# Two layer norms' rows written by ScalarE, with a scale and a shift per row, in an attention and expert block

### What does this kernel compute?

```python
def _layernorm(x, axis=-1, eps=1e-05):
    m = jnp.mean(x, axis=axis, keepdims=True)
    v = jnp.var(x, axis=axis, keepdims=True)
    return (x - m) / jnp.sqrt(v + eps)

x = x + _layernorm(attention(_layernorm(x)))        # 16 heads of 16, rotary, causal softmax, W_o
x = x + _layernorm(experts(_layernorm(x)))          # 16 experts, 4 per row; a shared expert; its own residual
```

### What does the change do?

VectorE makes shift = -mean x rstd for all four tiles in one small operation, and ScalarE writes the rows as Identity(scale x row + shift), with scale and shift per row. ScalarE's part of step LNR comes at the same place in the plan as VectorE's did, and so does its part of LNC; in the first sequence its copies of the weights follow its rows.

```diff
+        shift1 = place("shift1", [P, NT])
+        shift2 = place("shift2", [P, NT])
...
             def norm_rows(s):
+
                 dve.wait_ge(s_pow1, s + 1)
-                for t in range(NT):
-                    dve.tensor_scalar(x_ln[:, t, :], x_ln[:, t, :], mv1[:, t, 0:1], rstd1[:, t:t + 1],
-                                      ALU.subtract, ALU.mult).then_inc(s_xn, 1)
+                dve.scalar_tensor_tensor(shift1[:, :], mv1[:, :, 0], -1.0, rstd1[:, :], ALU.mult, ALU.mult).then_inc(s_sh1, 1)
...
             def xn2_rows(s):
                 dve.wait_ge(s_lnr, 2 * s + 2)
-                if s >= 2:
-                    dve.wait_ge(s_sc[s % 2], 256 * (s // 2))
-                for t in range(NT):
-                    dve.tensor_scalar(xr[:, s % 2, t, 0:D], x1[:, t, :], mv2[:, t, 0:1], rstd2[:, t:t + 1],
-                                      ALU.subtract, ALU.mult).then_inc(s_xn2, 1)
+                dve.scalar_tensor_tensor(shift2[:, :], mv2[:, :, 0], -1.0, rstd2[:, :], ALU.mult, ALU.mult).then_inc(s_sh2, 1)
...
-                elif kind == "LNR" and n == 0:
-                    act_e.wait_ge(s_small, 16)
-                    copy(w_hi[:, :], stage[:, C_O:C_GATE], s_whi)
-                    copy(w_gate[:, :, 0, :], stage[:, C_GATE:].rearrange("p (k e) -> p k e", k=KD), s_whi)
+                elif kind == "LNR":
+                    act_e.wait_ge(s_sh1, n + 1)
+                    for t in range(NT):
+                        act_e.activation(x_ln[:, t, :], x_ln[:, t, :], ACT.Identity, bias=shift1[:, t:t + 1],
+                                         scale=rstd1[:, t:t + 1]).then_inc(s_xn, 1)
+                    if n == 0:
+                        act_e.wait_ge(s_small, 16)
+                        copy(w_hi[:, :], stage[:, C_O:C_GATE], s_whi)
+                        copy(w_gate[:, :, 0, :], stage[:, C_GATE:].rearrange("p (k e) -> p k e", k=KD), s_whi)
+                elif kind == "LNC":
+                    act_e.wait_ge(s_sh2, n + 1)
+                    if n >= 2:
+                        act_e.wait_ge(s_sc[n % 2], 256 * (n // 2))
+                    for t in range(NT):
+                        act_e.activation(xr[:, n % 2, t, 0:D], x1[:, t, :], ACT.Identity, bias=shift2[:, t:t + 1],
+                                         scale=rstd2[:, t:t + 1]).then_inc(s_xn2, 1)
```

More of the change, by code:

```diff
@@ L380, in block_kernel @@
         s_pow1 = sem("rstd1_ready")
+        s_sh1 = sem("shift1_ready")
+        s_sh2 = sem("shift2_ready")
         s_xn = sem("xn_ready")
```

### Where does the old version spend its time?

How to read it: one execution, slowest core, us unless ns; L and a number is a source line. 1 busy time by engine, 2 the same in 40 slices (tenths; PEclk the granted TensorE clock), 3 DMA queues, 4 the chain that set the end, 5 groups by cost and what they waited for, 6 DMA issues and landing times.

```text
span 1100.6 us, 20602 instructions
## 1 busy us (share of the span) xinstructions
PE 864.0 (79%) x6580; PEld 625.0 (57%) x6580; DVE 662.3 (60%) x1906; ACT 447.1 (41%) x756; POOL 429.6 (39%) x416
## 2 busy tenths in 40 slices
PE   4359698897897897897975887859977799888863
PEld 3236375564664664664643545747865688767621
DVE  4477569777677677678566674444632233777633
ACT  2115454544444444444432555325533355433400
POOL 4322112134325325326213225374555556555610
PEclk9669899987887896887987999888998999988877
DMA  3675726226317317227384302542545567988653
GB/s 135 152 207 121 225 55 173 69 59 201 94 44 215 94 41 219 85 45 202 91 304 141 97 27 96 154 153 88 172 148 161 172 173 225 345 271 301 239 219 120
DMA packets 89175, 168.72 MB, mean 153 GB/s; under 512 B 14704, under 2 KB 56688, under 8 KB 88816
## 3 DMA queue, kind: packets, MB, share of 16 engines
q1 hardware_dynamic: 75248, 128.85, 40.1%
q0 software_dynamic: 13824, 38.55, 9.3%
HBM read 90.15 MB, written 76.68 MB: 152 GB/s over the span
## 4 chain that ended last, share of the span: by engine, by line
PE 39%; DVE 26%; issue 11%; DMA 9%; SPq 8%; ACT 4%; POOL 2%; another core or an unknown queue 1%; DVEq 0%; ACTq 0%; POOLq 0%
DVE nmax L780 8%; PE ring L1479 5%; PE ring L1258 4%; PE ring L1336 4%; PE ring L1259 4%; PE ring L1260 4%; DMA xg<-sorted_rows 3%; PE ring L1327 3%; PE ring L1302 2%; PE ring L1500 2%; DMA ykt<-expert_rows 2%; PE ring L1321 2%; SPq L591 2%; SPq L592 2%; PE ring L1379 2%
## 5 line engine op out<-in xcount | busy, mean ns | idle before, releaser
L780 DVE TENSOR_REDUCE nmax<-ring 128x2 f32<-128x1024 f32 (+3 forms) x256 | 200.7, 817 | 95.2 <-PE ring L1309 86.1
L1188 ACT ACTIVATE prob<-ring 128x1024 f32<-128x1024 f32 (+1 forms) x192 | 168.0, 881 | 213.5 <-PE ring L1327 195.5
L698 POOL DMA_INDIRECT expert_rows<-ys,dest x160 | 156.4, 978 | 136.3 <-ACT ys L1142 81.5
L690 POOL DMA_INDIRECT sorted_rows<-xr,idx_all x128 | 127.3, 995 | 82.0 <-DVE xr L939 48.9
L1479 PE MATMUL ring<-we,xh 128*128 x640 | 159.3, 394 | 0.0
L1479 PEld LDWEIGHTS ring<-we,xh 128*128 128x128 f32 x640 | 121.0, 199 | 14.2
L1002 DVE SCALAR_TENSOR_TENSOR sl<-sl,got,ring 128x128 f32<-128x128 f32 x160 | 48.3, 343 | 124.0 <-ACT sl L1240 76.1
L1302 PE MATMUL ring<-k_st,q_st 48*128 48x512 f32 (+3 forms) x512 | 86.7, 378 | 30.2 <-ACT prob L1188 16.7
L1336 PE MATMUL ring<-prob,v_sb 128*32 128x512 f32 (+3 forms) x1024 | 103.6, 505 | 4.1 <-ACT prob L1188 4.1
L668 POOL TENSOR_TENSOR rot<-rot 128x512 f32<-128x512 f32 x16 | 20.4, 1277 | 203.6 <-DVE rot L772 203.6
L1327 PE MATMUL ring<-q_st,k_st 50*128 50x384 f32 (+3 forms) x512 | 94.1, 406 | 0.0
(11 more groups left out here) (194 smaller groups left out, 1687.0 us busy)
## 6 DMA issues: line engine op xcount, KB each, us to landing
xg<-sorted_rows SPq DMA_DIRECT2D x160, 134.0 KB
parts<-part SPq DMA_DIRECT2D x32, 512.0 KB
ykt<-expert_rows SPq DMA_DIRECT2D x16, 1024.0 KB
k_st<-parts SPq DMA_DIRECT2D x64, 128.0 KB
q_st<-parts SPq DMA_DIRECT2D x64, 128.0 KB
we<-w_exp SPq DMA_DIRECT2D x1, 6144.0 KB, 20.0
sorted_rows<-zeros SPq DMA_DIRECT2D x2, 2144.0 KB, 10.9
sorted_rows<-zeros SPq DMA_DIRECT2D x32, 134.0 KB
```

What stands on the lines that cost most here:

```text
L690: pool.indirect_dma_start(out=xs[group_of(s)], out_offset=bass.IndirectOffsetOnAxis(ap=idx_all[:, s, t, k:k + 1], axis=0), in_=xr[:, s % 2 ...
L698: pool.indirect_dma_start(out=yk, out_offset=bass.IndirectOffsetOnAxis(ap=dest[:, j % 8, b:b + 1], axis=0), in_=ys[:, j % NYS, b, :], in_o ...
L780: dve.tensor_reduce(nmax[:, Q % 2, :, pp, qb], slot[:, :, col:col + (qb + 1) * P], AX.X, ALU.max, negate=True).then_inc(s_max, 1)
L1188: act_e.activation(prob[:, u % 2, 2 * half:2 * half + 2, 0:width], slot[:, :, 0:width], ACT.Exp, scale=SCALE).then_inc(s_exp, 1)
```

### What were the times without the change?

| | |
|---|---|
| median of 3 runs | 1101.77 us (1095.97 to 1105.91) |
| the profiled execution | 1102.48 us, span 1100.6 us |
| busy TensorE / VectorE / ScalarE / GpSimd | 864.0 / 662.3 / 447.1 / 429.6 us |
| shares of the chain that ended last | TensorE 39%, VectorE 26%, issue 11%, DMA 9%, ScalarE 4% |

### Faster or slower?

The kernel now needs 0.93% more time.

The kernel became slower: 1111.8 us median with the change (33 runs) against 1099.9 us before (33 runs), ratio 1.0093, 95% interval 1.0072 to 1.0113. By the ratio about 10 us were lost, where the forecast (1090 from 1101.8) had 12 gained.

A forecast was written before the change was run, and what follows sets the result against it. TensorE and VectorE, holding each other up through the score buffers, were taken to bound attention at about 83 us per sequence. 1101.8 - 12 - 3 + 3 gave about 1090 us, 8 times in 10 between 1072 and 1105.

The forecast's parts named there:

- VectorE and TensorE bound the attention, and ScalarE has slack: Attention stage: TensorE busy 70 and VectorE 60 of every 83 us make the period; ScalarE, at 37, has slack.
- the disturbed pass of the experts' norm would go: Experts' norm: 4.24 us on VectorE beside GpSimd's subtraction gives way to shorter work, saving 2.4 us in five sequences, 12 us.
- a pass costs ScalarE 385 ns: Both norms: 64 added ScalarE activations, each 385 ns by the nearest 128x256 row, 25 us in all.
- the input's norm would bring 3 us: Input's norm: VectorE gives 1.6 us per sequence to idle ScalarE; TensorE at 84% takes most away, leaving 3 us gained.
- held exponentials take 3 back: Attention: ScalarE's passes stand ahead of exponentials that TensorE waits for, 7.8 us in two sequences; about 3 us lost.
- The way to the other side: ScalarE's in-order passes make TensorE stand 1.6 us at each of 16 places, about 1127 us; slower by over 1%: 0.10.
- no table would be loaded more often: ScalarE: the added activations were expected to cause no more table loads.

### Why was the prediction wrong?

**The main cause.** ScalarE works in order, and the change put the input norm's four passes, with the wait for their shift, ahead of two exponentials of the running attention. At one such place ScalarE stands 1.62 us for the shift and writes for 2.07 us, and TensorE, which needs the exponentials, has a gap of 2.73 us that was not there before. At the five places of this kind TensorE's gaps sum to 13.1 us, where before it had 5.2 us of others there. With those four passes put behind the two exponentials in five of the eight sequences, and nothing else touched, the whole change took 1101.5 us against 1101.1 us of the kernel before (ratio 0.9998, 0.9964 to 1.0031); as made, it has the ratio 1.0093 (1.0072 to 1.0113). The gaps at these places went from 13.1 us to 0.7. The same edit to a kernel with the input's norm alone on ScalarE brought it from 1.0139 (1.0070 to 1.0208) to 0.9986 (0.9947 to 1.0025). Each of these ratios is to the kernel before in the same session, but not all sessions were on one chip.

**That VectorE and TensorE bound the attention, and ScalarE has slack: right in the sums, and misleading.** ScalarE was busy 37 of 83 us per sequence. But slack in the sum is not slack at each place: of the 213.5 us that ScalarE stood idle ahead of exponentials before, 195.5 ended with TensorE's scores, and TensorE stands in its turn for the exponentials. With the input norm's passes behind two exponentials the same work found room at no cost.

**That the disturbed pass of the experts' norm would go: this is the step that failed first.** The forecast put about 0.2 us on VectorE in the place of 4.24 us, and took 2.4 us per sequence in five sequences, 12 in all, from it. (The 4.24 us stood in four sequences, and 2.5 us in a fifth; so the sum was somewhat large even by its own terms.) The new tiny operation was held just as the first of the large passes had been: 3.02 us for 128x4, until 0.03 us after GpSimd's two subtractions had ended, where the first large pass took 3.16 us. VectorE's record of either begins 0.49 us before the first subtraction's; why it was not over by then, when it takes 0.15 us alone, is not shown. Then ScalarE's 2.07 us came behind it in series, and the transposes began 6.7 us after VectorE reached the step instead of 5.4. With the experts' norm alone on ScalarE the kernel took 1096.9 us against 1094.3 us, ratio 1.0045 (1.0015 to 1.0075): a small loss in place of a gain of 12 us. The page SBUF — State Buffer of the Trainium skill says (two separate sides) that VectorE and GpSimd share a pair of ports which whoever starts first holds for the whole instruction, and that a VectorE operation with two SBUF inputs meets it against a GpSimd operation that reads SBUF. A 128x16 operation of the routing agrees: it starts 0.15 us after a GpSimd subtraction, ends 0.04 us behind it and takes 1.16 us, where it takes 0.17 us alone. The 128x4 operation agrees in when it ends, 0.03 us behind GpSimd, but not by the records in who started first.

**That a pass costs ScalarE 385 ns: mis-sized.** It took 585 ns, and four in a row 2.07 us against 1.38 on VectorE. The 385 ns were those of an activation that reads PSUM and has no operands per row. This size matters: with plain copies in the place of the passes, the norm left out and the order as in the change, a pass took 404 ns and four in a row 1.33 us, and the kernel 1092.4 us against 1094.3 (ratio 0.9987, 0.9950 to 1.0023). So shorter passes at the same places take the loss back as well as a better order does. The page ScalarE: Activation LUTs of the Trainium skill (What ACT_TABLE_LOAD costs) gives 186 ns + 0.833 ns per element and 93 ns more for each operand per partition: an estimate by it is 399 ns for the copy and 585 with two operands. The traces agree, with medians of 400 and 585 ns.

**That the input's norm would bring 3 us and held exponentials take 3 back: wrong sign and size.** With the input's norm alone on ScalarE the kernel took 1108.4 us against 1094.3 us (ratio 1.0139, 1.0070 to 1.0208). The whole change's first rows of attention came at 111.4 us instead of 108.3: ahead of the attention TensorE waits for the norm's rows, 30.3 us in place of 28.2. The held exponentials come on top of that. The 3 us set against the gain were taken from waits as they stood before the change, 7.8 us in two sequences; the passes made new ones. TensorE's wait for exponentials up to 760 us doubled, from 16.7 to 32.1 us.

**The way to the other side was named, and given too little.** It said that TensorE would stand for ScalarE's passes at each of 16 places, and came to 1127 us. This is what happened, at part of the places: about 10 us. With its chance of 0.10 the mechanism that decided was taken for an unlikely one.

**That no table would be loaded more often: right.** There are 25 loads before and after.

**What stays open.** With the order at the five places changed the work taken off VectorE still brings nothing that can be measured. The traces, one execution of each kernel, show where: against the kernel before, the rows of the 24th of the 32 groups of heads come 4.5 us early with the reordered change, and those of the last group 1.6 us late; with the experts' norm alone on ScalarE they come 8.6 and 3.1 us early. The change as made is 4.2 us late at the 24th group, 8.7 us behind the reordered one, and 13.5 us late at the last. So in its trace most of the lag is made in the last eight groups, behind the last of the five places, where the reordered one loses 6.1 us too. All three write the experts' norm on ScalarE; with the input's norm alone there, in either order, the last eight groups lose no more than 0.6 us. What the experts' norm costs in these groups was not tried.

Executions of one kernel differ by 10 us, and the change as made was not run beside the reordered one. Nor was it shown whether the clock has a part in the loss. TensorE ran the matmuls behind the gap at a granted clock of 0.50, 0.41 us for 128x256 where before they took 0.28. But before had its own stretch at 0.50 some microseconds earlier, and over 185 to 600 us the mean was 0.84 before and 0.86 after.

### What carries over to other kernels?

Before moving work to an engine with low busy time, look at what stands behind the new place in that engine's own order, and who waits for it. Work with time to spare, here rows that are wanted some 15 us later, goes behind the urgent operation and not ahead of it. Work that is itself urgent, here the experts' rows, gains nothing from going later: with these rows behind two exponentials the kernel took 1114.0 us against 1094.3 (ratio 1.0195, 1.0128 to 1.0262). If an operation is longer than its like, ask what held it, and whether that will hold its successor too, however small.

### What did the runs show of the hardware?

An activation with a scale and a shift per row took 184 ns more than a plain copy of the same 128x256 (588 against 404 ns), nearly a half more. A VectorE operation on 128x4 numbers took 3.02 us beside GpSimd's subtractions and 0.15 us without.
